# Output projection of the first chunk in two halves in two successive steps of the last attention unit

**Trace summary.** How to read it: one execution, slowest core, us unless ns; L and a number is a source line. 1 busy time by engine, 2 the same in 40 slices (tenths; PEclk the granted TensorE clock), 3 DMA queues, 4 the chain that set the end, 5 groups by cost and what they waited for, 6 DMA issues and landing times.

```text
span 594.4 us, 11496 instructions
## 1 busy us (share of the span) xinstructions
PE 579.0 (97%) x3888; PEld 404.2 (68%) x3888; DVE 402.5 (68%) x797; ACT 283.5 (48%) x410; POOL 144.8 (24%) x231
## 2 busy tenths in 40 slices
PE   6999999999999999999999999999999999999997
PEld 4788888888886644534444444444548889898886
DVE  5875666664689679888888888888543744546423
ACT  4442333323453666666666656666673332323222
POOL 1036100000266661424242414242420100100000
PEclk9999999999999999999999999999999999999999
DMA  8400000000188341212031302110000000000000
GB/s 288 177 2 1 1 0 0 1 0 2 27 216 221 71 124 39 81 29 82 27 80 27 80 27 80 36 47 2 2 0 1 1 36 0 2 35 0 35 1 35
DMA packets 21777, 28.51 MB, mean 48 GB/s; under 512 B 4208, under 2 KB 17264, under 8 KB 21616
## 3 DMA queue, kind: packets, MB, share of 16 engines
q1 hardware_dynamic: 21744, 28.08, 16.3%
HBM read 19.48 MB, written 8.39 MB: 47 GB/s over the span
## 4 chain that ended last, share of the span: by engine, by line
PE 81%; issue 6%; ACT 4%; DVE 3%; DMA 3%; POOL 1%; SPq 1%; ACTq 0%; DVEq 0%; POOLq 0%
PE bank L554 26%; PE pair L569 13%; PE bank L815 11%; PE bank L770 11%; PE pair L798 9%; ACT probs L1118 2%; PE bank L776 2%; PE pair L512 2%; PE pair L540 1%; DMA w_raw<-in_w3t 1%; PE pair L725 1%; DMA parts<-stage 1%; DVE mp L1432 1%; PE bank L737 1%; PE bank L785 1%
## 5 line engine op out<-in xcount | busy, mean ns | idle before, releaser
L1432 DVE TENSOR_REDUCE mp<-bank 128x1 f32<-128x512 f32 (+3 forms) x304 | 179.1, 652 | 26.5 <-PE bank L770 12.8
L554 PE MATMUL bank<-xt,w 128*128 (+1 forms) x756 | 185.1, 393 | 0.5 <-DVE w L1263 0.5
L1118 ACT ACTIVATE probs<-pair 128x1024 f32<-128x1024 f32 (+1 forms) x160 | 140.4, 940 | 61.0 <-PE pair L798 61.0
L554 PEld LDWEIGHTS bank<-xt,w 128*128 128x128 f32 x756 | 137.8, 188 | 27.9 <-DVE w L1263 0.9
L770 PE MATMUL bank<-ks,qs 96*128 96x512 bf16 (+3 forms) x384 | 101.5, 329 | 0.9 <-DVE mp L1432 0.6
L569 PE MATMUL pair<-w,uh 128*128 128x256 f32 x504 | 100.8, 284 | 0.8 <-DVE ul L1274 0.8
L798 PE MATMUL pair<-qs,ks 99*128 99x512 bf16 (+3 forms) x384 | 86.1, 327 | 3.6 <-ACT probs L1118 3.0
L978 ACT CAST uh<-u 128x512 fp32r<-128x512 f32 x63 | 39.0, 620 | 105.0 <-DVE u L1269 92.6
L1269 DVE TENSOR_TENSOR u<-u,bank 128x512 f32<-128x512 f32 x63 | 43.1, 684 | 67.2 <-PE bank L554 65.4
L569 PEld LDWEIGHTS pair<-w,uh 128*128 128x128 f32 x504 | 82.6, 191 | 3.9 <-DVE ul L1274 1.4
L1274 DVE TENSOR_TENSOR ul<-u,uh 128x512 fp32r<-128x512 f32 x63 | 45.1, 715 | 45.7 <-ACT uh L978 45.7
(11 more groups left out here) (141 smaller groups left out, 509.8 us busy)
## 6 DMA issues: line engine op xcount, KB each, us to landing
parts<-stage SPq DMA_DIRECT2D x32, 192.0 KB, 2.9
qs<-parts SPq DMA_DIRECT2D x16, 192.0 KB, 2.8
qs<-parts SPq DMA_DIRECT2D x48, 64.0 KB, 2.7
ks<-parts SPq DMA_DIRECT2D x16, 192.0 KB, 3.0
ks<-parts SPq DMA_DIRECT2D x48, 64.0 KB, 2.6
x<-in_x SPq DMA_DIRECT2D x3, 512.0 KB, 10.0
out_tokens<-x SPq DMA_DIRECT2D x3, 512.0 KB, 2.6
w_raw<-in_w2t SPq DMA_DIRECT2D x1, 1024.0 KB, 8.1
```

What stands on the lines that cost most here:

```text
L554: last = nc.tensor.matmul(ps[hc % 2][:], w[:, wp, d, hc * P:(hc + 1) * P], xt[:, bass.ds(c, 1), xp, d, :].rearrange("p o t -> p (o t)"), s ...
L1118: nc.scalar.activation(probs[:, probs_place(s, par, last), 2 * p:2 * p + 2, 0:n], ps_s[p][:, :, 0:n], ACT.Exp, scale=SCALE).then_inc(p_don ...
L1432: nc.vector.reduce_max(mp[:, at:at + heads], src[:, 0:heads * n].rearrange("p (h n) -> p h n", n=n), AX.X).then_inc(ring_free, 1)
```

**Timings so far.**

- median of 3 runs: 596.02 us (595.83 to 597.36)
- the profiled execution: 596.01 us, span 594.4 us
- PE busy: 579.0 us, 97% of the span
- DVE busy: 402.5 us, 68%
- ACT busy: 283.5 us, 48%
- POOL busy: 144.8 us, 24%
- PE's share of the chain that ended last: 81%
- granted TensorE clock, all 40 slices: 9 tenths or more of full speed

**Computes.**

```python
def _L0_attn_ref(x, Wqkv, bqkv, Wo, bo):
    kqv = (x @ Wqkv + bqkv).reshape(b, s, 3, NUM_HEADS, HEAD_SIZE)     # 16 heads of 16
    q, k, v = kqv[:, :, 0], kqv[:, :, 1], kqv[:, :, 2]
    scores = jnp.einsum('bsnh,btnh->bnst', k, q) / math.sqrt(HEAD_SIZE)
    scores = jnp.triu(scores) + -10000.0 * jnp.tril(ones, k=-1)
    attn = jax.nn.softmax(scores, axis=2)
    out = jnp.einsum('bnkq,bknh->bqnh', attn, v).reshape(b, s, 256)
    return out @ Wo + bo

def _L0_ffn_ref(x, W1, W2, W3):
    hidden = fwht(silu(x @ W1.T) * (x @ W3.T))                         # 1024 hidden
    return hidden @ W2.T

x = x + 0.5 * _L0_ffn_ref(_layernorm(x), W1, W2, W3)
x = x + _L0_attn_ref(_layernorm(x), Wqkv, bqkv, Wo, bo)
x = x + 0.5 * _L0_ffn_ref(_layernorm(x), W1, W2, W3)
```

**Change tried.** The twelve matmuls of token tiles 0 and 1 stay in slot 2; the twelve of tiles 2 and 3 move to slot 3. VectorE's signal (wo_done) is still given once, after the last of them. The projections of the other chunks keep their form.

```diff
-            def output_projection(c, place=T_BANKS):
+            def output_projection(c, place=T_BANKS, tiles=range(TPC)):
 
                 pe.wait_ge(at_lo, c + 1)
                 pe.wait_ge(at_hi, c + 1)
-                for t in range(TPC):
+                for t in tiles:
                     for n, (d, (wp, xp)) in enumerate([(d, p) for d in range(ND) for p in PASSES]):
                         last = nc.tensor.matmul(place[t // 2][:, (t % 2) * D:(t % 2 + 1) * D],
                                                 xa[:, xp, d, t * P:(t + 1) * P], wo[:, wp, d, :],
                                                 start=n == 0 and t % 2 == 0, stop=n == 5, skip_group_check=True)
-                last.then_inc(wo_done, 1)
+                if tiles[-1] == TPC - 1:
+                    last.then_inc(wo_done, 1)
...
-                            if last and t == WO_SLOT:
-                                output_projection(0, FREE_BANKS)
+                            if last and t in (WO_SLOT, WO_SLOT + 1):
+                                output_projection(0, FREE_BANKS, range(2 * (t - WO_SLOT), 2 * (t - WO_SLOT) + 2))
```

**Effect.** The kernel needs nearly the same time, 0.47% more.

| | median us | range | ratio to the kernel before (95%) |
|---|---|---|---|
| kernel before, 6 runs | 597.57 | 595.83 to 599.28 | |
| with the change, 6 runs | 599.71 | 597.65 to 602.69 | 1.0047 (1.0027 to 1.0066) |

The ratio says that the change made the kernel slower by 0.47%, which is 2.8 us (1.6 to 3.9); the two medians themselves lie 2.1 us apart. The profiled execution took 600.77 us, one of the slower of the six, with a span of 598.8 us, 4.4 us more than the span before. The absolute times also wander: the kernel before, 596.02 us in its first three runs, had a median of 597.57 us over all six. Ratios are therefore the main measure in what follows.

The account below looks back on a forecast made before the run. The prediction took the kernel to be bound around the change by TensorE, through one handover to VectorE and back without slack. Its sum was 596.02 + 1.96 = 597.98 us, given as 598.0 us, range 597.4 to 598.5 us.

Parts of the forecast that it names:

- the handover that it named: TensorE's projection to VectorE's addition and normalisation, and back to TensorE's transposes; no slack, TensorE idles 0.18 us there.
- The last projection matmul comes 1.96 us later: Slot 3 of the projection: values and scores begun at 428.59 and 429.58 go first, delaying VectorE's only signal 1.96 us.
- The earlier exponentials give nothing back: Next step's exponentials start some 1.6 us earlier, but nothing on TensorE waited for them, so it reaches the transposes unchanged.
- The way to the other side: Later scores steps, waiting for ScalarE between 437 and 440 us, run closer, returning 0.5 us or more: 597.4 us; within 0.3%, chance 0.33.
- The handover costs exactly those 1.96 us: From addition to normalisation, VectorE and GpSimd have no idle piece to absorb the delay; TensorE idles about 2.1 us.
- Behind the handover everything shifts as a whole: After the transposes, values, scores and exponentials keep their order; TensorE, busy 6.00 of 6.00 us from 442, gives nothing back.
- The absolute time: Whole kernel: 596.02 us before plus 1.96 us, predicted as 598.0 us; slower by over 0.3% had a chance of 0.64.

**Why the prediction was wrong in size, and right in the handover that it named.**

The main cause of the measured outcome: VectorE may add the projection to x only after its last matmul, and the change put one values step and one scores step ahead of that matmul. The chain from that addition to the normalised rows had no slack, so TensorE came to their transposes at the same time as before and waited 2.45 us instead of 0.18. With that wait filled by useless matmuls, so that the lateness is left without an idle TensorE, the kernel took 0.33% (0.22 to 0.44) more than the original, 2.0 us. The measured 0.47% (0.27 to 0.66) is more than that, and what the filling shows of the rest is TensorE's clock, which in three of four profiles fell to half behind that wait.

Step by step:

- **The last projection matmul comes 1.96 us later, by the length of the values and scores put before it.** Right. The addition started 1.94 us later (430.59 against 428.76, with 0.11 us between the traces). With the whole, undivided projection moved to the same end it started at the same time and took at least as long (599.66 us beside 599.59); with only the values between the halves the kernel lost 0.15% (0.03 to 0.27). The place of the last matmul is what counts in the main; a small cost of dividing, or of not dividing, is not excluded.
- **The earlier exponentials give nothing back.** Right. The next exponentials started at 428.67, not 430.23, which is 1.45 us with the 0.11 us taken off, but TensorE reached the transposes no sooner. From there to the next chunk's transposes it took 9.59 us where it had taken 9.58, in a profile of the changed kernel without a fall of the clock. The way to the other side, 0.5 us returned by scores that run closer together, did not happen.
- **The handover costs exactly those 1.96 us.** A little short. The normalisation itself took 2.05 us and not 1.74, so the transposes were 2.24 us late. Shifted by 2 us it overlapped two GpSimd instructions (from 435.15 and from 436.48) where it had overlapped one. With half the lateness, when it overlapped one again, it took 1.68 us. This is read from the traces; no run isolated it. The Trainium skill, page "SBUF — State Buffer", section "Who interferes with whom", says that such a VectorE instruction (a tensor_scalar) can take the ports that it shares with GpSimd, and that the one that comes second then waits. The trace agrees in direction: of the four normalisations before, the one beside GpSimd took 774 ns and the others 400 to 401, and in the changed kernel the two beside GpSimd took 711 and 771 ns and the others 403. That is 0.31 to 0.37 us more each, and not the whole 0.62 or 0.64 us that such a GpSimd instruction lasts.
- **Behind the handover everything shifts as a whole, so that an idle TensorE costs only its idle time.** This is the step that failed. The sum had no term for the clock: it went by matmul durations at 2.4 GHz and left out what 2 us without work do to them. In four profiles with 2.45 us of idle time the granted clock fell to 0.50 in three, for 6.8, 3.4 and 3.4 us, and the stretch behind the transposes took 2.32, 1.08 and 1.63 us longer; in the fourth it did not fall. In four profiles with 0.18 to 1.21 us of idle time at this place it never fell there. Filling the wait with 2 us of matmuls brought the medians down by 1.17 us (divided projection) and 2.25 us (whole), though the filled kernels do more work. The timed executions point the same way: the mean granted clock was 0.9960 over 24 executions with the wait left open, 0.9978 over 39 of the kernel before and 0.9985 over 23 with it filled. The Trainium skill, page "TensorE: Matmul & The Clock Gate", section "HAM oscillation — how this bites in real kernels", tells of a kernel whose waits for data throw it back to the lower clock again and again; here a single wait of 2.45 us was followed by 0.50 in three profiles of four.
- **The absolute time.** This term missed too, and by more microseconds. 598.0 us, range 597.4 to 598.5, was built on 596.02 us for the kernel before; over all six runs that kernel's median was 597.57 us. That is 1.55 of the 1.73 us between the sum of 597.98 us and the measured 599.71. Either miss would have been enough by itself: with only the base wrong the time is 597.57 + 1.96 = 599.5 us, and with only the cost wrong it is 596.02 x 1.0047 = 598.8 us, both above the range. The kernel before spread from 595.12 to 598.73 us in its 39 runs beside the experiments. A range 1.1 us wide was narrower than this spread, whatever the change did. A slowdown of 0.33%, as the 1.96 us come to, still lies inside the measured interval of 0.27 to 0.66%: the first comparison alone does not show the clock's part, the filled kernels do.

What stays open: in how many of the timed executions the clock fell at this place, since a single execution shows only its mean over the whole program, and two profiles had a fall near the start, at 8.5 and 9.2 us, that has nothing to do with the change; and whether the undivided late projection is a little slower than the divided one (ratios 1.0067 and 1.0075 beside 1.0047 and 1.0052, intervals overlapping).

**What to carry to other kernels.**

When an engine works in program order, the last piece that a signal stands for sets when the other engine starts: before work is spread over later steps, look at how long the consumer's result has been waited for. Here a wait of 0.18 us meant no slack at all, and the 1.94 us put before the signal came back as 2.3 us more of idle time, a normalisation that was 0.3 us longer included. Dividing a piece can help the consumer only if the first part has a signal of its own; this is argued from the code, where the one signal follows the last matmul, and no run tried a second signal. If a wait on TensorE grows to some 2.5 us, add a term for the clock behind it, and test it with matmuls of no use in the gap: if the kernel with more work is the faster one, the clock was the cost.

**What the runs showed of the hardware that was not expected.**

- The lower clock came after only 2.45 us without a matmul, and not every time (three profiles of four). The fall began while TensorE still idled (436.6), 0.2 us after it had resumed (437.2), or 1.3 us after (438.5), and lasted 6.8, 3.4 and 3.4 us. So the same wait cost 0 to 2.3 us more behind it, 0 and 2.3 us in two profiles of the same code. Near the start of the program it also fell in two profiles behind waits of only 1.50 and 1.39 us, soon after others of 0.47 and 0.17 us.
- A kernel with 2 us of extra matmuls was faster than the one without: 598.42 against 599.59 us, and 598.76 against 601.01 us.
- The last two stores of 256 KB landed 2.0 or 2.1 us after their issue in seven profiles and 2.6 and 4.0 us in one, which lengthened that span by 1.9 us: the stores were issued at the same times as in the changed kernel with the wait filled, and the spans were 598.4 and 596.5 us. This is as much as the effect under study.
